# Output projection on transposed heads, rstd folded into the quantisation scale, casts moved to ScalarE, seven runs instead of eight

## The chip, the cores and the metric

One Trainium2 chip, all 8 cores. The metric is device time in microseconds of the slowest core, from one launch of the program. The cores exchange nothing. Each computes 256 of the 2048 output tokens, every eighth one, against all keys up to its own token, so all cores carry the same load.

## The reference

A layer norm, causal attention with 16 heads of 8 channels, a residual, a second layer norm, and a gated feed-forward layer whose operands are rounded to a 4-bit float grid (FP4) block by block.

```python
# x: (1, 2048, 128), Wq, Wo: (128, 128), Wkv: (256, 128); w_gate, w_up: (352, 128), w_down: (128, 352)
def attention(x):                         # x already normalised
    q = x @ Wq.T;  k, v = split(x @ Wkv.T, 2)
    q, k, v = heads(q), heads(k), heads(v)          # 16 heads of 8
    sim = einsum('bhid,bhjd->bhij', q * 8 ** -0.5, k)
    sim = where(causal_mask, -max_float, sim)
    e = exp(sim - max(sim))
    out = einsum('bhij,bhjd->bhid', e, v) / (sum(e) + 1e-8)
    return merge(out) @ Wo.T

def fp4_quant_dequant(x):                 # blocks of 16 along the last dimension
    scale = maximum(max(abs(x)) / 6.0, 1e-12)
    xn = x / scale
    return GRID[searchsorted(MID, abs(xn))] * sign(xn) * scale     # GRID = 0, .5, 1, 1.5, 2, 3, 4, 6

x = x + attention(layernorm(x))
f = layernorm(x)
gate, y = fp4_linear(f, w_gate), fp4_linear(f, w_up)
x = x + fp4_linear(silu(gate) * y, w_down)
```

## The kernel before

Everything is float32 at the end; queries and keys are split into three bf16 parts so that bf16 products add up to nearly float32 scores.

**Order of work.** The program is a list of steps. `make_orders` is a planner that runs once on the host: it gives each step a time per engine (`stages`), its prerequisites (`needs`) and a rank, simulates the engines, and hands each engine a fixed order plus a fixed bank of PSUM (7 shared banks of 512 float32) for every step that needs one. On the chip each engine runs its list strictly in order and waits on semaphores. `take` makes TensorE wait until the previous holder of the step's bank has been drained, so a late drain stops TensorE at that step and all behind it.

**Setup.** The own tokens (block `"q"`, 2 tiles of 128) and four chunks of keys (blocks 0 to 3, 4 tiles each) are loaded (`load`), normalised (`ln_stats`, `ln_rstd`, `ln_norm`), transposed (`x_T`), projected to queries or keys (`proj`) and to values (`proj_v`). Three bf16 parts of each projection are made: part 1 is a cast (L942, L952), `rest_1` subtracts it (L719, L724), part 2 is a cast (L946), part 3 another subtraction (L728). Each part goes by DMA into the tiles `QP` and `KP` (`spread`, six DMAs of 128 KB a block), which hold one pair of heads per column block.

**Attention.** The 16 heads form 4 quads. A *run* `(lo, hi, quad)` covers query groups lo to hi (8 groups of 32 queries) of one quad; a *unit* is the part of a run in one half of the queries. `score` computes scores with the queries on the partitions (L1159, masks added by L1164), and VectorE reduces each bank to its maximum (L1024); `max` negates the unit's maxima (L1031) and GpSimd splits them into three parts (L895 to L901); `max_T` puts them as three extra rows into `QP` (L1235, L982). Then `prob` computes the scores again, transposed and with the maximum subtracted (L1180), ScalarE takes the exponential (L932), GpSimd clears the masked triangle (L851), and `pv` multiplies by the values with a column of ones (L1207): per quad an accumulator of 4 heads x (8 outputs + the denominator). `acc` copies it to SBUF (L938).

**Output projection.** `out_T` transposes the accumulator of a run (L1240), VectorE adds epsilon (L1071), takes the reciprocal of 4 denominators per token (L1073) and scales (L1077). When all quads of half m (128 tokens) are there, `attn_T` transposes back (L1244, L987) and `out_proj` multiplies by Wo (L1247); L1085 adds the residual.

**Feed-forward.** `f_stats`, `f_rstd` (GpSimd, L905, L907), `f_norm` (L1095), nine steps of quantisation (`quantise`, L772 to L790: largest magnitude, scale, reciprocal, divide, take the exponent, round by adding and subtracting, scale back) in two halves, `f_T`, `gate_up` (L1260, tanh L959, L1105, L1108), nine steps on each half of the hidden row (half 0 and half 1), `h_T`, `down_0` and `down` (L1275), L1115, and the store. The FFN weights are quantised by the same nine steps (`"w"` twice, 128x352 each, and `"wd"`) and transposed (`w_T`, `wd_T`). `quant_engine` says which steps GpSimd takes.

**Warm steps.** `idle` issues products of the identity with itself, whose result nobody reads. The planner has 64 + 26 + 26 steps `warm` of three such products (L1129), which it puts where TensorE would have nothing to do; those released by `out_proj` ("x", 26) and by `gate_up` ("h", 26) of the last half are all executed, and what fits nowhere stands at the end of TensorE's list.

## Time and profile before

| what | us |
|---|---|
| median of 3 runs | 110.99 (110.61 to 112.05) |
| the profiled execution | 111.48 |
| its span, first to last instruction of the slowest core | 109.7 |
| spans of the eight cores | 107.5 to 109.7 |

The profiled execution took 1.8 us more than its span and 0.5 us more than the median. Busy times and shares are those of the slowest core. In the chain of waits each piece of time is given to the work that the end really waited for. Engine names: PE TensorE, DVE VectorE, ACT ScalarE, POOL GpSimd, SP SyncE.

### The profile page before, as it was taken

How to read it: one execution, taken by the hardware profiler on the slowest of the kernel's cores; microseconds unless marked ns; L12 is line 12 of the kernel's file. 1: busy time of each engine (PE TensorE's matmuls, PEld its weight loads, DVE VectorE, ACT ScalarE, POOL GpSimd, SP SyncE). 2: the span in 40 equal slices, each digit the busy share in tenths (PEclk: the TensorE clock that was granted, in tenths of full speed). 3: DMA queues.
4: the chain of work that ended last, by engine and by line, in shares of the span. 5: the costliest groups of instructions: out<-in, count | busy, mean ns of one | idle time of the engine just before them, and what ended most of it. 6: DMA issues, size and time to landing. Idle time of an engine off the chain costs nothing.

```text
span 109.7 us, 5480 instructions; the slowest of 8 cores (107.5 to 109.7 us)
## 1 busy us (share of the span) xinstructions
PE 97.3 (89%) x2315; PEld 76.3 (70%) x2315; DVE 91.2 (83%) x284; ACT 70.1 (64%) x160; POOL 50.9 (46%) x162
## 2 busy tenths in 40 slices
PE   2969999989978998699999999979899797929997
PEld 2958777757657774576776667868668565919896
DVE  4838999698999999999999999999957706994941
ACT  3970347937846967299998798969898773002220
POOL 7553659736968644501561144616662250209000
PEclk9999999999999999999999999999999999999999
DMA  1986085898630200000000000000000000000000
GB/s 22 256 254 197 3 215 160 254 269 215 182 106 0 54 9 6 0 6 0 6 0 6 6 0 6 6 6 6 6 0 6 6 0 0 6 0 0 6 24 24
DMA packets 4823, 6.38 MB, mean 58 GB/s; under 512 B 640, under 2 KB 3712, under 8 KB 4800
## 3 DMA queue, kind: packets, MB, share of 16 engines
q1 hardware_dynamic: 4032, 4.21, 14.1%
q0 software_dynamic: 480, 1.31, 4.2%
q10 hardware_dynamic: 288, 0.52, 2.0%
q8 instruction: 18, 0.29, 1.1%
q14 instruction: 5, 0.04, 0.1%
HBM read 1.98 MB, written 0.13 MB: 19 GB/s over the span
## 4 chain that ended last, share of the span: by engine, by line
DVE 49%; PE 35%; DMA 7%; issue 3%; ACT 3%; POOL 1%; SPq 0%; ACTq 0%
DVE part_max L1024 37%; DMA x_sb<-x_keys 7%; PE ps L1129 6%; PE ps L1207 5%; PE ps L1180 5%; PE ps L1226 4%; PE ps L1230 3%; PE ps L1260 2%; PE ps L1275 2%; DVE stats L1042 2%; PE ps L1220 1%; PE ps L1159 1%; DVE neg_max L1031 1%; ACT probs L932 1%; DVE xn L1052 1%
## 5 line engine op out<-in xcount | busy, mean ns | idle before, releaser
L932 ACT ACTIVATE probs<-ps 128x384 f32<-128x384 f32 (+6 forms) x104 | 42.8, 453 | 8.6 <-PE ps L1180 6.2
L1024 DVE TENSOR_REDUCE part_max<-ps 128x1 f32<-128x512 f32 (+2 forms) x74 | 44.2, 669 | 0.4 <-PE ps L1159 0.4
L1180 PE MATMUL ps<-QP,KP 128*32 128x256 bf16 (+11 forms) x704 | 34.8, 249 | 1.0 <-issue 0.7
L1159 PE MATMUL ps<-KP,QP 128*32 128x512 bf16 (+1 forms) x320 | 28.6, 360 | 1.1 <-DVE part_max L1024 0.6
L1207 PE MATMUL ps<-probs,V 128*9 128x128 f32 (+11 forms) x704 | 27.9, 248 | 0.6 <-POOL probs L851 0.6
L851 POOL TENSOR_SCALAR_AFFINE_SELECT probs<-probs 128x64 f32<-128x64 f32 (+1 forms) x72 | 18.6, 270 | 18.2 <-ACT probs L932 17.0
L1180 PEld LDWEIGHTS ps<-QP,KP 128*32 128x32 bf16 x704 | 18.6, 96 | 7.0 <-DVE part_max L1024 1.8
L1129 PE MATMUL ps<-ident_b 128*128 128x128 bf16 x298 | 20.7, 230 | 2.0 <-POOL ident_b L838 2.0
L1129 PEld LDWEIGHTS ps<-ident_b 128*128 128x128 bf16 x298 | 19.6, 104 | 2.7 <-POOL ident_b L838 2.0
L1207 PEld LDWEIGHTS ps<-probs,V 128*9 128x9 f32 x704 | 16.0, 90 | 3.7 <-POOL probs L851 0.9
L1159 PEld LDWEIGHTS ps<-KP,QP 128*32 128x32 bf16 x320 | 9.8, 95 | 4.3 <-DVE part_max L1024 1.2
L1164 PE MATMUL ps<-strip_mask,ident_b 128*32 128x256 bf16 x128 | 8.9, 272 | 0.0
L982 ACT CAST QP<-ps 3x512 bf16<-3x512 f32 (+1 forms) x10 | 4.9, 494 | 3.2 <-PE ps L1235 3.0
L895 POOL CAST neg_parts<-neg_max 128x4 bf16<-128x4 f32 (+1 forms) x10 | 2.3, 226 | 9.2 <-DVE neg_max L1031 9.2
L1226 PE MATMUL ps<-xn_T,wa 128*128 128x512 f32 (+1 forms) x10 | 5.1, 596 | 0.2
L1235 PE MATMUL ps<-ident_b,neg_parts 128*3 128x128 bf16 x32 | 3.4, 218 | 2.0 <-DVE part_max L1024 1.7
L860 POOL TENSOR_TENSOR rstd<-var_eps,minus_half 128x4 f32<-128x4 f32 (+1 forms) x5 | 5.0, 1002 | 0.4
L946 ACT CAST parts<-qk_rest 128x512 bf16<-128x512 f32 x5 | 3.1, 618 | 3.3 <-DVE qk_rest L719 2.3
L1230 PEld LDWEIGHTS ps<-wa,xn_T 128*128 128x128 f32 x32 | 4.2, 193 | 1.4 <-issue 1.4
L882 POOL DMA_DIRECT2D KP<-parts x8 | 4.5, 561 | 0.6 <-ACT parts L952 0.6
L1220 PE MATMUL ps<-ident,xn 128*128 128x128 f32 x18 | 3.6, 297 | 1.1 <-DVE xn L1052 1.1
L1052 DVE TENSOR_SCALAR xn<-x_sb,mean_var,rstd 128x128 f32<-128x128 f32 x16 | 4.5, 351 | 0.1
(106 smaller groups left out, 128.7 us busy)
## 6 DMA issues: line engine op xcount, KB each, us to landing
KP<-parts SPq DMA_DIRECT2D x16, 128.0 KB, 2.8
...
```

What stands on the lines that cost most here:

```text
L851: nc.gpsimd.affine_select(out=newest, in_=newest, compare_op=ALU.is_ge, fill=0.0, base=CORES - 1, pattern=[[0, heads], [CORES, SUB]], chan ...
L860: nc.gpsimd.tensor_tensor(rstd[:, k, 0:t], var_eps[:, k, 0:t], minus_half[:, 0:t], ALU.pow).then_inc(rstd_done, 1)
L932: nc.scalar.activation(probs[:, i % P_RING, 0:n], ps[:, bank_of[step], 0:n], ACT.Exp).then_inc(prob_done, 1)
L1024: ins = nc.vector.tensor_reduce(maxima[:, slots[0]:slots[-1] + 1:slots[-1] - slots[0] or 1], pieces, AX_X, ALU.max)
L1052: nc.vector.tensor_scalar(xn[:, n, t], tokens[:, t], mean_var[:, n, t, 0:1], rstd[:, n, t:t + 1], ALU.subtract, ALU.mult).then_inc(xn_done, 1)
L1129: pe.matmul(ps[:, ACC_BANK, OWN:OWN + P], ident_b[:], ident_b[:], start=True, stop=True, skip_group_check=True)
L1159: mm = pe.matmul(ps[GROUP * h:GROUP * (h + 1), slot, col:col + w], QP[:, 2 * g + k, head, GROUP * r:GROUP * (r + 1)], KP[:, 2 * g + k, k0: ...
L1164: mm = pe.matmul(ps[GROUP * h:GROUP * (h + 1), slot, col - STRIP:col], ident_b[:, 0:GROUP], strip_mask[:], start=False, stop=True, skip_gr ...
L1180: mm = pe.matmul(tile[c:c + GROUP, k * w:(k + 1) * w], KP[:, pair, kt * P + c:kt * P + c + GROUP], QP[:, pair, :, subs.start * SUB:subs.st ...
L1207: mm = pe.matmul(ps[rows:rows + DH + 1, ACC_BANK, end - n:end], V1[:, kt, g * QUAD + h, :], probs[:, i % P_RING, h % heads * n:(h % heads ...
L1226: mm = pe.matmul(bank[:, 0:w], wq if a[0] == "q" else wk, xn_T[:, n, 0:w], start=True, stop=True)
L1230: mm = pe.matmul(bank[:, t * P:(t + 1) * P], xn_T[:, n, t * P:(t + 1) * P], wv, start=True, stop=True)
```

## The change

1. **Output projection transposed.** `acc` adds epsilon while it copies (ScalarE, with a bias). `norm_out` replaces `out_T`: one product with `den_rows` puts each head's denominator on all 32 rows of the head, VectorE takes the reciprocal of that whole tile from PSUM (128 partitions x 128 or 256 columns) and multiplies the accumulator by it. The result is already the left operand of the projection: `proj_0` and `out_proj` add the four quads' products with `wo_in`, a copy of Wo padded with zero rows, loaded by its own DMA. `attn_T` and its copy are gone.
2. **rstd folded in.** `f_norm` only subtracts the mean and divides by 6; f_rstd comes in as the scalar of steps 1 and 3 of the quantisation, with one more small operation on GpSimd.
3. **Splitting on TensorE.** `rest_1` and the subtraction of part 3 are gone: the projection stays in its bank, TensorE adds minus the cast part by a bf16 product with `minus_ident_b`, and the next part is again a cast from the bank. All 15 casts but one (chunk 0, part 3) are on ScalarE. The head scale moves into `wq_heads`.
4. **Normalising chunks 2 and 3 on ScalarE**, with a bias computed by VectorE.
5. **Masks of two leftover strips in one product** of 512 columns.
6. **Seven runs**: (2,8,2) and (0,2,2) become (0,8,2); 9 units, 73 banks of scores instead of 10 and 74.
7. **Loads**: chunks 1 to 3 wait for chunk 0 and all go by SP; the FFN weights and Wo are loaded after the last spread of chunk 3. GpSimd's queue issues 18 spreads instead of 10.
8. **Planner**: other constants, priority by the length of the way to the end plus a bias instead of the table of ranks, two banks for `prob` instead of one, weights quantised behind unit 7 (`WEIGHTS_BEHIND = len(UNITS) - 2`) and three of their nine steps on GpSimd (6, 7, 8).

```diff
-W_SLACK = 1.5
+W_SLACK = 0.7886
-RUNS = [(0, 2, 3), (0, 2, 2), (0, 4, 1), (0, 4, 0), (2, 8, 2), (2, 8, 3), (4, 8, 0), (4, 8, 1)]
+RUNS = [(0, 2, 3), (0, 4, 0), (0, 4, 1), (2, 8, 3), (0, 8, 2), (4, 8, 0), (4, 8, 1)]
-WEIGHTS_BEHIND = len(UNITS) - 1
-POOL_JOBS = {"w": (8,), "wd": (), "x": (), "h": (6, 7, 8)}
+CASTS_ON_VEC = ((0, 2),)
+NORM_ON_ACT = (2, 3)
+WEIGHTS_BEHIND = len(UNITS) - 2
+POOL_JOBS = {"w": (6, 7, 8), "wd": (), "x": (8,), "h": (6, 7, 8), "last h": ()}
...
+    if kind == "norm_out":
+        n = len(segs_done(a[0]))
+        return ("pe", 0.05 + 0.22 * n), ("vec", 0.2 + 0.22 * n)
...
-    if kind == "load" and a[0] in ACT_LOADS and eng == "act":
+    if kind == "load" and eng == "sp" and a[0] not in ("q", 0):
+        return after("load", 0, extra=CHUNK_LATENCY[0])
     if kind == "load_wf" and eng == "sp":
-        return after("load", CHUNKS - 1, by="sp")
+        return [need for r, _ in spreads(CHUNKS - 1) for need in after("spread", CHUNKS - 1, r)]
...
+        def cast(eng, copy, step):
+            kind, b = step
+            part = ("proj", "part_2", "part_3").index(kind)
+            if kind == "proj":
+                eng.wait_ge(shared_filled, filled(step))
+            else:
+                eng.wait_ge(rest_filled, rest_no[step] + 1)
+            copy(parts[:, block_no(b), part], ps[:, bank_of["proj", b]]).then_inc(cast_done[kind][cast_engine(b, part)], 1)
...
             elif i == 1:
-                ins = unit.tensor_scalar(scale, amax, 1.0 / 6.0, 1e-12, ALU.mult, ALU.max)
+                sixth = f_rstd[:, job[1]:job[1] + 1] if of_x else 1.0 / 6.0
+                ins = unit.tensor_scalar(scale, amax, sixth, 1e-12, ALU.mult, ALU.max)
...
-                    nc.scalar.copy(acc_sb[:, g, GROUP * lo:GROUP * hi],
-                                   ps[:, ACC_BANK, 0:GROUP * (hi - lo)]).then_inc(acc_drained, 1)
+                    nc.scalar.activation(acc_sb[:, g, GROUP * lo:GROUP * hi], ps[:, ACC_BANK, 0:GROUP * (hi - lo)],
+                                         ACT.Identity, bias=den_eps[:]).then_inc(acc_drained, 1)
...
-                elif kind == "out_T":
+                elif kind == "norm_out":
...
-                    nc.vector.tensor_scalar(den[:, run, 0:n], heads[:, :, :, DH], DEN_EPS, None, ALU.add).then_inc(den_done, 1)
-                    nc.vector.reciprocal(rden[:, run, 0:n], den[:, run, 0:n]).then_inc(rden_done, 1)
+                    nc.vector.reciprocal(rden[:, g, cols], ps[:, bank_of[step], 0:n]).then_inc(rden_done, 1)
                     vec.wait_ge(rden_done, out_no[step] + 1)
-                    for i, s in enumerate(segs):
-                        ins = nc.vector.tensor_tensor(
-                            attn[:, s, g * QUAD * DH:(g + 1) * QUAD * DH].rearrange("p (h d) -> p h d", d=DH),
-                            heads[:, i, :, 0:DH], rden[:, run, i].unsqueeze(2).broadcast_to([P, QUAD, DH]), ALU.mult)
-                    ins.then_inc(shared_drained["vec"], 1)
+                    nc.vector.tensor_tensor(attn[:, g, cols], acc_sb[:, g, cols], rden[:, g, cols],
+                                            ALU.mult).then_inc(shared_drained["vec"], 1)
...
-                    vec.wait_ge(f_rstd_done, m + 1)
-                    nc.vector.tensor_scalar(fx[:, m], x1[:, m], f_mean_var[:, m, 0:1], f_rstd[:, m:m + 1],
+                    vec.wait_ge(f_means_done, m + 1)
+                    nc.vector.tensor_scalar(fx[:, m], x1[:, m], f_mean_var[:, m, 0:1], 1.0 / 6.0,
...
+                elif kind in ("part_2", "part_3"):
+                    wait_cast(pe, b, part)
+                    pe.wait_ge(idents_ready, 2)
+                    pe.matmul(ps[:, bank_of["proj", b]], minus_ident_b[:], parts[:, block_no(b), part], start=False, stop=True,
+                              skip_group_check=True).then_inc(rest_filled, 1)
...
+                    elif kind == "norm_out":
+                        mm = pe.matmul(bank[:, 0:len(segs) * P], den_rows[:], acc_sb[:, g, segs[0] * P:(segs[-1] + 1) * P],
+                                       start=True, stop=True)
+                    elif kind in ("proj_0", "out_proj"):
+                        for run in runs_done:
+                            mm = pe.matmul(bank[:, 0:D], attn[:, g, m * P:(m + 1) * P], wo_in[:, g],
+                                           start=(run == runs_of(m)[0]), stop=(kind == "out_proj"), skip_group_check=True)
```

The planner's new order is best seen at three places. Source lines in the rows of the changed kernel are its own: 1042 is the score reduction (1024 before), 1049 the negated maximum (1031), 784 to 804 the steps of the quantisation (772 to 790), 1094 and 1096 the reciprocal and the multiplication of `norm_out`, 1176 and 1182 scores and masks, 1198 `prob` (1180), 1225 `pv` (1207), 1269 `max_T` (1235), 1276 the product of `norm_out`, 1316 `down` (1275), 1146 the warm products (1129).

**VectorE, the last unit of scores.** Before:

```order
57 L1024 TENSOR_REDUCE part_max<-ps 128x1 x12
58 L1024 TENSOR_REDUCE part_max<-ps 128x2
59 L1031 TENSOR_REDUCE neg_max<-part_max 128x4
60 L772 TENSOR_REDUCE q_scale<-wgu_in 128x22 x2
61 L774 TENSOR_SCALAR q_scale<-q_scale 128x22 x2
62 L776 RECIPROCAL q_scale<-q_scale 128x22 x2
63 L779 SCALAR_TENSOR_TENSOR q_a<-wgu_in,q_scale 128x352 x2
```

and now:

```order
50 L787 TENSOR_SCALAR q_scale<-q_scale 128x22 x2
51 L789 RECIPROCAL q_scale<-q_scale 128x22 x2
52 L793 SCALAR_TENSOR_TENSOR q_a<-wgu_in,q_scale 128x352
53 L1042 TENSOR_REDUCE part_max<-ps 128x1 x2
54 L793 SCALAR_TENSOR_TENSOR q_a<-wgu_in,q_scale 128x352
55 L1042 TENSOR_REDUCE part_max<-ps 128x1 x3
...
62 L798 TENSOR_SCALAR q_m<-q_m 128x352
63 L1042 TENSOR_REDUCE part_max<-ps 128x1 x2
64 L1042 TENSOR_REDUCE part_max<-ps 128x2
65 L1049 TENSOR_REDUCE neg_max<-part_max 128x4
66 L1094 RECIPROCAL rden<-ps 128x256
67 L1096 TENSOR_TENSOR attn<-acc_sb,rden 128x256
```

Six steps on each half of the gate and up weights moved from behind the last maximum to between the last reductions, and the first `norm_out` follows the last maximum directly; three more stand behind it (rows 68 to 73).

**TensorE, from the last scores to the maxima of the last unit (`max_T`).** Before:

```order
243 L1159 MATMUL ps<-KP,QP 32x256 x4
244 L1164 MATMUL ps<-strip_mask,ident_b 32x256 x4
245 L1180 MATMUL ps<-QP,KP 32x160 x8
246 L1207 MATMUL ps<-probs,V 9x192 x4
...
258 L1180 MATMUL ps<-QP,KP 32x256 x8
259 L1207 MATMUL ps<-probs,V 9x80 x4
260 L1207 MATMUL ps<-probs,V 9x64 x4
261 L1235 MATMUL ps<-ident_b,neg_parts 3x128 x4
```

and now:

```order
255 L1176 MATMUL ps<-KP,QP 32x256 x8
256 L1182 MATMUL ps<-strip_mask,ident_b 32x512 x4
257 L1198 MATMUL ps<-QP,KP 32x96 x8
258 L1276 MATMUL ps<-acc_sb,den_rows 128x256
259 L1276 MATMUL ps<-acc_sb,den_rows 128x128 x2
260 L1276 MATMUL ps<-acc_sb,den_rows 128x256
261 L1225 MATMUL ps<-probs,V 9x128 x8
...
264 L1198 MATMUL ps<-QP,KP 32x32 x8
265 L1225 MATMUL ps<-probs,V 9x128 x8
266 L1269 MATMUL ps<-ident_b,neg_parts 3x128 x4
```

Four products of `norm_out` moved in ahead of `max_T`. By the planner's table of banks, the `prob` of row 264 takes the bank of the first of them and `max_T` the bank of the second; two of the last run's `prob` take those of the third and fourth.

**TensorE, the end of its list.** Before:

```order
349 L1267 MATMUL ps<-ident,hg 88x128 x2
350 L1275 MATMUL ps<-wd_T,hq_T 88x128 x2
351 L1129 MATMUL ps<-ident_b 128x128 x3
352 L1275 MATMUL ps<-wd_T,hq_T 88x128 x2
353 L1129 MATMUL ps<-ident_b 128x128 x27
```

and now:

```order
316 L1146 MATMUL ps<-ident_b 128x128 x12
317 L1308 MATMUL ps<-ident,hg 88x128 x4
318 L1146 MATMUL ps<-ident_b 128x128 x6
319 L1316 MATMUL ps<-wd_T,hq_T 128x128 x4
320 L1146 MATMUL ps<-ident_b 128x128 x102
```

The number of warm products behind the last product of `down` goes from 27 to 102.

## Rows read from the trace of the kernel before

**Rows 1.** The page: span, busy time by engine, and the chain's shares.

```profile
span 109.7 us, 5480 instructions; the slowest of 8 cores (107.5 to 109.7 us)
PE 97.3 (89%) x2315; PEld 76.3 (70%) x2315; DVE 91.2 (83%) x284; ACT 70.1 (64%) x160; POOL 50.9 (46%) x162
...
DVE 49%; PE 35%; DMA 7%; issue 3%; ACT 3%; POOL 1%; SPq 0%; ACTq 0%
```

**Rows 2.** The chain of waits: start, length in us, what.

```profile
1.25 7.30 DMA x_sb<-x_keys
...
27.40 4.29 DVE part_max L1024 x7
...
62.37 7.79 DVE part_max L1024 x13
...
70.18 0.18 DVE neg_max L1031
...
71.99 0.52 ACT QP L982
...
107.42 1.51 PE ps L1129 x27
```

**Rows 3.** Busy us by window, instruction counts in brackets; clock, DMA share, GB/s.

```profile
5.00:10.00 5.00, 4.08 (x51) 3.49 (x50) 2.74 (x17) 2.84 (x2) 1.65 (x7) 1.00 0.94 258
...
30.00:40.00 10.00, 8.75 (x310) 6.54 (x314) 9.90 (x20) 6.42 (x21) 6.86 (x28) 1.00 0.18 49
40.00:50.00 10.00, 8.63 (x291) 6.17 (x279) 9.93 (x19) 7.21 (x19) 3.62 (x17) 1.00 0.02 5
50.00:60.00 10.00, 10.00 (x285) 7.03 (x288) 9.89 (x21) 9.31 (x24) 4.24 (x20) 1.00 0.01 3
60.00:70.00 10.00, 9.95 (x324) 7.18 (x319) 9.97 (x18) 8.49 (x21) 3.76 (x18) 1.00 0.02 5
```

**Rows 4.** Timeline of the setup: start, length in us, engine, line, operation.

```profile
5.01 0.49 DVE L1042 BATCH_NORM_STATS2 stats<-x_q 128x6 f32<-128x128 f32 x2
...
8.57 0.87 DVE L1042 BATCH_NORM_STATS2 stats<-x_sb 128x6 f32<-128x128 f32 x4 [0.92 <-DMA x_sb<-x_keys]
...
11.52 1.12 DVE L1052 TENSOR_SCALAR xn<-x_sb,mean_var,rstd 128x128 f32<-128x128 f32 x4
...
13.79 0.58 ACT L967 COPY xn_T<-ps 128x512 f32<-128x512 f32 x1
...
23.47 1.02 DVE L1024 TENSOR_REDUCE part_max<-ps 128x1 f32<-128x512 f32 x2
```

**Rows 5.** Groups by shape: busy us, mean ns of one.

```profile
L932 ACT ACTIVATE probs<-ps 128x512 f32<-128x512 f32 x22 | 12.4, 602 | 1.4 <-PE ps L1180 1.0
...
L776 DVE RECIPROCAL q_scale<-q_scale 128x22 f32<-128x22 f32 x3 | 0.7, 261 | 0.0
...
L776 DVE RECIPROCAL q_scale<-q_scale 128x4 f32<-128x4 f32 x4 | 0.6, 178 | 0.0
...
L779 DVE SCALAR_TENSOR_TENSOR q_a<-fx,q_scale 128x64 f32<-128x64 f32 x4 | 0.7, 218 | 0.0
...
L779 DVE SCALAR_TENSOR_TENSOR q_a<-wgu_in,q_scale 128x352 f32<-128x352 f32 x2 | 0.9, 504 | 0.0
```

**Rows 6.** Timeline of VectorE and GpSimd behind the last maximum.

```profile
70.27 0.94 DVE L772 TENSOR_REDUCE q_scale<-wgu_in 128x22 f32<-128x352 f32 x2
...
73.56 0.95 DVE L786 TENSOR_TENSOR q_a<-q_a,q_m 128x352 f32<-128x352 f32 x2
...
75.03 1.74 POOL L790 TENSOR_TENSOR wgu_in<-q_a,q_scale 128x352 f32<-128x352 f32 x2 [3.20 <-DVE q_a L788]
```

**Rows 7.** Timeline of the tail.

```profile
90.35 0.27 ACT L938 COPY acc_sb<-ps 128x128 f32<-128x128 f32 x1 [0.25 <-PE ps L1207]
...
93.32 0.29 DVE L1085 TENSOR_TENSOR x<-ps,x_q 128x128 f32<-128x128 f32 x1
...
107.45 0.29 DVE L1115 TENSOR_TENSOR y_sb<-ps,x 128x128 f32<-128x128 f32 x1 [1.93 <-PE ps L1275]
```

440 lines of the change are left out of this document (230 added, 210 removed).

## The prediction

> **What bounds the kernel now.** I read the page first, then the chain of waits from its end backwards, then the timeline at the places where the chain changes engine. The page says only that VectorE and TensorE are both nearly full [rows 1]: that is an average over stages. The chain splits the span into four. (1) To the first score reduction at 23.47 [rows 4]: loads, layer norm, projection, splitting, spreading. (2) From there to the last negated maximum, which ends at 70.35 [rows 2]: 46.9 us in which VectorE does little but reduce scores; 13 reductions take 7.79 us, 0.60 us each [rows 2], and VectorE is 99% busy in every window [rows 3]. (3) From the last maximum to the residual addition of the last half of the tokens at 93.32 [rows 7]: 23.0 us of TensorE and ScalarE on what remains of `prob` and `pv`. (4) From there 14.1 us to the end of the last product of `down`, about 107.4 [rows 2, 7]: a chain of small operations. Behind it come 27 warm products, 1.51 us, to 108.9 [rows 2], and the store, which ends the span at 109.7 [rows 1]; the store's share from the start of the last addition at 107.45 [rows 7] is 2.25 us. The profiled execution is 1.8 us over its span.
>
> The reader should see that (2) ends when VectorE has reduced its last bank, and that (3) is as long as the work that TensorE and ScalarE have put off until then. A change of order moves work between the two.
>
> **Stage 1, the first reduction: 22.5 instead of 23.5.** Ahead of chunk 0 there are now 577 KB (own tokens 128, attention weights 193, the chunk 256) and not the chunks 1 to 3 and the FFN weights as well; at the 258 GB/s of the window in which the loads ran [rows 3] that is 2.2 us, so the chunk is there at about 5, not at 8.57 [rows 4]. VectorE is busy with fills until 5.01 [rows 4] and gets two small chained operations for `den_eps` (0.5 us with their gaps), its statistics of the own tokens, two scalings of `wq_heads` (0.35), then chunk 0: from about 6.8. With the distance of before from statistics to normalising (11.52 - 8.57 = 2.95 [rows 4], less the 0.2 us in which the next block stood between) `xn` of chunk 0 starts at about 9.5, 2.0 us earlier. Part of this is lost again: ScalarE now carries the casts, all in one list. From `xn_T` of chunk 0 (about 11.2) to the first part of chunk 2 its list holds 3 copies and 8 casts of 0.6 us each (a 128x512 copy takes 0.58 [rows 4]), 4 normalisations of about 0.28 and 1.4 us of values: 9.1 us, and about 0.9 us of waiting for the projection between the first copy and the cast of it. That gives 21.2; TensorE has the values and a rest product of chunk 2 in front of the first score, 1.0 us, and the reduction starts 0.3 later: 22.5. Bounds: 21.5 if ScalarE's operations overlap in their ends, and 23.5 (nothing gained) if GpSimd's queue, 18 issues instead of 10, lets a spread of chunk 0 or the queries land late. Eight fewer subtractions and eight fewer normalisations on VectorE are worth nothing here: it waits.
>
> **Stage 2, to the last maximum: 50.7 us instead of 46.9.** VectorE: 73 reductions instead of 74, and two of the removed ones were half as wide, so -0.15; one negated maximum less, -0.17; two subtractions or `out_T` pieces that stood in between go, about -1.2; the weights' steps move in, from 70.27 to 73.56 [rows 6], +3.3, their three steps on GpSimd being off its list. Sum 48.7. That is VectorE's demand with the 0.4 us of gaps that it had. TensorE: it had some 2.7 us free between 30 and 70 [rows 3]. By the columns in the two orders, at 4 products side by side and one column per cycle at the granted 2.4 GHz (the level the rows show, 1.00), 7.6 us of `prob` and `pv` stood behind the last scores, and now 4.2: 3.4 us more fall into this stage, and five rest products. The merged masks stream as many columns as before; they save instructions, which nobody waits for. So both engines are full, and each waits for the other now and then through the three banks for scores. I add 2.0 us of such waits. Bounds 48.3 (no more waits than before) and 52.5. The last maximum is then at 22.5 + 50.7 = 73.2, 2.9 us later than before.
>
> **Stage 3, to the residual of the last half: 17.2 us instead of 23.0.** Less is left: one run of `prob` and `pv`, its 16 exponentials, about 7 us on ScalarE (nine of the 512-column ones at 0.5 to 0.6 [rows 5]), the copies of the weights 1.4 us. Here the new waits count, because TensorE goes in order. The reciprocal now runs over 128 or 256 columns. The trace has it only at 4 and 22 columns: 178 and 261 ns [rows 5], 4.6 ns per further column. An ordinary operation with two operands costs 218 ns at 64 and 504 at 352 columns [rows 5], 1.0 ns per column. Going by the reciprocal's own rows, 128 columns take 0.75 us and 256 take 1.34; the planner's table has 0.2 + 0.22 per 128 columns for reciprocal and multiplication together, which in those terms would be 0.64 for 256 where I get 1.34 + 0.42. Directly behind the last maximum VectorE has 256, 128, 128, 256 columns of this: 5.4 us in all. `max_T` of the last unit needs the bank of the second: it can start only 1.76 + 1.04 = 2.8 us after the last maximum, where it came 1.2 us after before (70.35 to 71.56, and its copy ended at 72.5 [rows 2]). GpSimd has a weight step (0.87 us, half of the 1.74 [rows 6]) in front of the maxima's parts; that is hidden by the 2.8. So the maxima are in `QP` at +3.8, the exponentials and the copies run to about +12.2, the last masks and the last eight `pv` to +13.9. Down weights: their nine steps (3.9 us) begin only at +5.4 and end at +9.4, at about the time when TensorE comes to `wd_T`, no cost. Then `acc` 0.3, the product 0.3, reciprocal and multiplication of the last quad 1.05, waits and the last projection 0.6: +16.2. Since `f_T` of the first half stands between the last two `norm_out` on TensorE and needs VectorE's 14 steps and two of GpSimd's behind the down weights, and two reciprocals queue up, I add 1.0: 17.2. Before, the same piece from the last `acc` to the addition took 93.32 - 90.35 = 3.0 [rows 7]; now it takes 3.3 and gains nothing from the transposition that is gone. If the reciprocal cost only what other operations cost, `max_T` would be 1.1 us earlier and the end another 0.8: 15.3 is the lower bound.
>
> **Stage 4: 13.7 us instead of 14.1.** Folding rstd takes GpSimd's 0.9 us out of the way, but before VectorE had other work in this gap, and the count of its operations up to `f_T` is the same: 4.8 us both times. In the last half the two halves of the hidden row now go side by side and finish 0.4 us earlier against the last product.
>
> **The end: +5.7 us of warm products.** The planner's 52 warm steps behind the last `out_proj` are fixed in number. With fewer gaps to fill, 102 products stand behind the last product of `down`. 27 of them took 1.51 us [rows 2], so 102 take 5.7. The store needs 2.25 us from there, so the end of the span passes to TensorE, at 3.4 us of pure waiting.
>
> Sum: 22.5 + 50.7 + 17.2 + 13.7 + 5.7 = 109.8, against 109.7. With 1.8 us around the span 111.6, and since the profiled execution was 0.5 over the median, **111.1 us**. The useful chain ends 3.3 us earlier than before; the warm products take it back.
>
> **Rival 1: faster, 108.2.** The wide reciprocals are no dearer per column than other operations and the engines interlock no more than before. Stage 3 is then 15.3, and stage 2 or 1 gives another 1.0. For it: the reciprocal's slope flattens a little from row to row, and VectorE's gaps in stage 2 before were near zero [rows 3]. Against: the two rows of the reciprocal. Chance 0.25, with deeper cases (107) in it.
>
> **Rival 2: slower, 114.8.** The reciprocal runs each column eight times as long as an ordinary operation: 8.4 ns, so 1.2 us for 128 columns and 2.3 for 256. Behind the last maximum VectorE then needs 9.2 us, `max_T` starts at +4.2 instead of +2.8, the fourth bank comes free at +8.6, the down weights are ready at about +12.5 with TensorE waiting at `wd_T`, and the last two quads cost 0.9 more: together +3.7. It decides from about 7 ns per column. For it: nothing in the rows; against it the 4.6 ns. Chance 0.15. The Trainium skill, in "VectorE: DVE Perf Modes", section "First, the fixed hardware budget", says that Reciprocal is an iterative divide with a repeat count of 8, not a Newton iteration. By that rule the time would be this rival's; the trace shows an operation that does cost several times an ordinary one per column, but about half of eight, at 22 columns at most.
>
> **Rival 3: stage 1 or 2 misses, 113.5.** A spread of chunk 0 or of the queries lands late behind GpSimd's longer list, so that nothing of the first microsecond is gained, and the score banks interlock for 4 us instead of 2. Chance 0.10.
>
> **Rival 4: the warm products don't end last.** Then the time would be 3.4 us lower, 107.7. They are unconditional instructions in TensorE's list, and before they ended 0.8 us short of the span's end [rows 1, 2]. Chance 0.02, counted in rival 1's.
>
> **How the numbers follow.** The forecast's own case, 109.5 to 112.7, has 0.50. A measurement of this kernel can tell about 2% from no change, that is 108.8 and 113.2. Faster by over 2%: rival 1 without its upper edge, 0.24. Slower by over 2%: rival 2 whole and half of rival 3 and the forecast's edge, 0.22. Within: 0.54. The range must leave out no more than a tenth on each side: 107.6 to 114.8.
>
> **What the profile of the changed kernel would show.** First reduction at 21.5 to 23.5; the last negated maximum at 72 to 74.5, with VectorE's idle time in between put down to score products of TensorE; reciprocals of 128 and 256 columns with means of 0.75 and 1.34 us, and TensorE or its weight loads waiting at `max_T` for VectorE's `attn`; the last `down` product ending 3 us earlier than before, 102 warm products of 5.7 us behind it and the chain ending in them. The prediction is wrong if the reciprocal is far from 4.6 ns, or if VectorE's waits in stage 2 come to 4 us or to nothing.

## The result: 6% slower, and the profile after

| | before | after |
|---|---|---|
| median of 4 runs, us | 111.41 (110.61 to 112.05) | 118.45 (117.86 to 119.07) |
| ratio of the runs | | 1.0636, 95% interval 1.0539 to 1.0733 |
| profiled execution, span of its slowest core | 109.7 | 116.1 |

The prediction was 111.1 with a range to 114.8, so it missed by 7.35 us. Ratios use only executions in which both halves of the chip ran alike, and the profiled execution of the last experiment (e13) is not one of them, so its stage lengths are to be read with care. The page of the changed kernel, its span, the busy shares of TensorE and VectorE in 40 slices, the granted clock, and the shares of the chain of waits, answers to [rows 1]:

```profile
span 116.1 us, 5294 instructions; the slowest of 8 cores (114.6 to 116.1 us)
PE 103.7 (89%) x2222; PEld 80.2 (69%) x2222; DVE 90.0 (78%) x255; ACT 70.0 (60%) x163; POOL 56.9 (49%) x178
...
PE   2999998999999899998999999939999860699999
DVE  5869480198999999976989999999997579869100
PEclk9999999999999999999999999995999999558999
...
PE 65%; DVE 22%; ACT 5%; POOL 4%; issue 4%; POOLq 0%; DVEq 0%
```

The reader should see that VectorE no longer carries the chain (22% where it was 49%), that TensorE is idle for one slice near 97 us, and that its clock falls behind it. The chain of waits, start and length in us, answers to [rows 2]:

```profile
74.54 1.67 DVE rden L1094
...
90.69 0.43 PE ps L1276 x2
91.15 0.97 DVE rden L1094
92.14 0.29 DVE attn L1096
92.43 0.88 DVE rden L1094
93.33 0.30 DVE attn L1096
93.68 0.50 PE ps L1287 x2
94.21 0.30 DVE x L1102
...
99.76 0.27 ACT fxq_T L1006
100.17 2.68 PE ps L1301 x8
102.85 2.87 PE ps L1146 x30
...
110.14 5.70 PE ps L1146 x102
```

The profiled execution took 117.86 us, 1.8 more than its span as before, but this time it was the fastest of the four and not 0.5 us over the median. So 1.1 of the 7.35 us are no stage's: they are the distance between the profiled execution and the median. The stages account for 6.3 us of span.

The chain enters the wide reciprocals as soon as the last maximum is out, passes two more of them ahead of the last residual addition, meets a `gate_up` of 2.68 us, and ends in 102 warm products.

The slowest core alone misleads here, and did so in the prediction: all eight cores run the same program, so each profile gives every stage eight times. Below, stage lengths are the median of the eight cores, with stage 4 taken to the start of the last addition of `y_sb` (it starts 0.03 us behind the last `down`), and "rest" what is left of the span. The medians of a row come from different cores and need not add up to the median of the span.

| kernel | first reduction | stage 2 | stage 3 | stage 4 | rest | span |
|---|---|---|---|---|---|---|
| before | 22.33 | 46.88 | 21.78 | 14.17 | 2.29 | 108.6 |
| after | 22.90 | 51.17 | 19.44 | 15.89 | 5.91 | 115.4 |

Before, the slowest core had its first reduction at 23.47 [rows 4] and a stage 3 of 22.97, 1.1 and 1.2 us over the median. Stage 1 was thus not shortened: it is 0.6 longer. Stage 2 gives back more (4.3 us) than stage 3 gains (2.3), and stage 4 and the rest add 5.3. For stage 4 the median flatters the kernel before: three of its cores took 15.7 to 15.8 us there (more below), and by the mean of the eight cores the stage grew by 1.0 us (14.7 to 15.7), not 1.7.

### The profile page after: what moved, and what is told of

Its sections match the earlier page's. It is cut to its first block, busy times and chain, and to the rows that moved or that the text cites. A ratio compares the mean times of both kernels' runs of the same rounds, so it can differ in the third digit from the quotient of the medians.

```text
span 116.1 us, 5294 instructions; the slowest of 8 cores (114.6 to 116.1 us)
## 1 busy us (share of the span) xinstructions
PE 103.7 (89%) x2222; PEld 80.2 (69%) x2222; DVE 90.0 (78%) x255; ACT 70.0 (60%) x163; POOL 56.9 (49%) x178
## 4 chain that ended last, share of the span: by engine, by line
PE 65%; DVE 22%; ACT 5%; POOL 4%; issue 4%; POOLq 0%; DVEq 0%
PE ps L1146 15%; PE ps L1225 12%; PE ps L1176 11%; PE ps L1198 10%; DVE part_max L1042 10%; DVE rden L1094 4%; PE ps L1301 2%; PE ps L1182 2%; PE ps L1316 2%; PE ps L1258 2%; PE ps L1269 2%; PE ps L1264 2%; PE ps L1287 1%; ACT xn L963 1%; PE ps L1234 1%
## 5 line engine op out<-in xcount | busy, mean ns | idle before, releaser
L1042 DVE TENSOR_REDUCE part_max<-ps 128x1 f32<-128x512 f32 (+1 forms) x73 | 44.9, 676 | 3.9 <-PE ps L1182 2.2
L955 ACT ACTIVATE probs<-ps 128x512 f32<-128x512 f32 (+9 forms) x100 | 37.5, 489 | 9.8 <-PE ps L1225 5.9
L1198 PE MATMUL ps<-QP,KP 128*32 128x256 bf16 (+14 forms) x672 | 30.9, 258 | 1.4 <-DVE attn L1096 1.3
L1225 PE MATMUL ps<-probs,V 128*9 128x128 f32 (+13 forms) x672 | 28.0, 261 | 1.1 <-issue 0.8
L716 ACT CAST parts<-ps 128x512 bf16<-128x512 f32 x14 | 8.1, 583 | 4.8 <-PE ps L1258 2.5
L907 POOL DMA_DIRECT2D KP<-parts x14 | 7.6, 543 | 3.7 <-ACT parts L716 3.6
L1094 DVE RECIPROCAL rden<-ps 128x128 f32<-128x128 f32 (+1 forms) x6 | 7.3, 1217 | 1.2 <-PE ps L1276 1.2
L1182 PE MATMUL ps<-strip_mask,ident_b 128*32 128x256 bf16 (+1 forms) x100 | 8.2, 302 | 0.0
L800 POOL TENSOR_TENSOR q_a<-q_a,q_m 128x352 f32<-128x352 f32 (+1 forms) x4 | 3.0, 763 | 4.7 <-DVE q_m L798 4.7
L1258 PE MATMUL ps<-xn_T,wa 128*128 128x512 f32 x8 | 4.5, 641 | 0.1
```

The costliest lines, as they stand in the source:

```text
L716: copy(parts[:, block_no(b), part], ps[:, bank_of["proj", b]]).then_inc(cast_done[kind][cast_engine(b, part)], 1)
L907: pool.dma_start(dst[r:MAX_ROW:PRODUCTS], parts[:, block_no(b), which[r]]).then_inc(qk_spread_2[b], 16)
L955: nc.scalar.activation(probs[:, i % P_RING, 0:n], ps[:, bank_of[step], 0:n], ACT.Exp).then_inc(prob_done, 1)
L1042: ins = nc.vector.tensor_reduce(maxima[:, slots[0]:slots[-1] + 1:slots[-1] - slots[0] or 1], pieces, AX_X, ALU.max)
L1094: nc.vector.reciprocal(rden[:, g, cols], ps[:, bank_of[step], 0:n]).then_inc(rden_done, 1)
L1182: mm = pe.matmul(ps[GROUP * h:GROUP * (h + 1), slot, col - masked:col], ident_b[:, 0:GROUP], strip_mask[:, 0:masked], start=False, stop=Tr ...
```

## The experiments

All times are medians, ratios are against the kernel before on the same chip. Line numbers of the changed kernel are those of the profile shown above.

### The two costs at the end

```diff
 e1                 if (a[0] != "start" or not values_seen) and n_pe < last_product:
 e2                 if a[0] != "start" or not values_seen or n_pe > last_proj:
 e3                 both conditions
```

`n_pe` is the step's place in TensorE's list, `last_proj` that of `out_proj` and `last_product` that of `down` of the last half.

> The changed kernel without the 102 warm products that stand behind the last product of down on TensorE. Theory: they are pure cost, since the store ends about 2.3 us behind the last down and they end 5.7 us behind it. The time falls by 3.4 us, from 118.4 to about 115.0, with the last down product still at about 110.1. Rival: they keep something going that the store needs (or the span's end hangs on another engine), and less than 1 us comes back.

> The changed kernel with the 38 warm steps of the group start that stand behind the last output projection in TensorE's list executed (114 products more; 78 of them between that projection and f_T of the last half). The warm products at the end stay. Theory: the idle TensorE between 95.4 and 99.3 lets the granted clock fall to 0.50 up to 105, and this is worth 2.2 us in stage 4; covered, the clock stays at 1.00, the eight products of gate_up take about 1.4 us and not 2.7, and the time is about 116.2. Rival: the low clock only slows warm products, or the extra products stand in the way of f_T by as much as they save; the time stays within 0.5 us of 118.4.

> Both edits together: the warm steps behind the last output projection executed, none behind the last product of down. Theory: the two costs lie in different stages and add, 118.4 - 3.4 - 2.2 = 112.8, still a little above the kernel before. Rival: they share a cause, and it is no better than the better one of the two, about 115.

| kernel | time | ratio (interval) | stage 2 | stage 3 | stage 4 | rest |
|---|---|---|---|---|---|---|
| e1, no warm products at the end | 114.62 | 1.0275 (1.020 to 1.035) | 51.55 | 19.38 | 15.82 | 2.29 |
| e2, covered | 117.20 | 1.0508 (1.045 to 1.057) | 51.07 | 19.41 | 15.15 | 5.91 |
| e3, both | 114.04 | 1.0216 (1.017 to 1.027) | 51.19 | 19.51 | 15.15 | 2.26 |

The tail is confirmed: the rest shrinks by 3.6 us and the time by 3.8. The two costs lie in different stages, as expected, but e3 is only 0.6 us below e1. The clock is confirmed in kind and not in size: 2.2 us of stage 4 were expected and 0.7 came. In the changed kernel TensorE did nothing between 95.4 and 99.3, and then ran slowly. By window: busy us of TensorE, weight loads, VectorE, ScalarE, GpSimd, then the granted clock:

```profile
95.00:97.00 2.00, 0.37 (x3) 0.10 (x1) 1.86 (x9) 0.44 (x2) 1.14 (x3) 1.00 0.00 0
97.00:99.00 2.00, 0.00 (x0) 0.00 (x0) 2.00 (x16) 0.00 (x0) 0.00 (x0) 0.85 0.00 0
99.00:101.00 2.00, 1.28 (x4) 1.05 (x5) 2.00 (x13) 0.27 (x1) 0.00 (x0) 0.50 0.00 0
101.00:103.00 2.00, 2.00 (x11) 1.85 (x10) 0.91 (x4) 0.43 (x2) 1.85 (x4) 0.50 0.00 0
103.00:105.00 2.00, 2.00 (x22) 2.00 (x21) 1.73 (x9) 0.21 (x1) 1.14 (x3) 0.50 0.00 0
```

0.50 is the lower of the two levels, 1.2 GHz. Covered (e2), the clock stays at 1.00 and the timeline has `gate_up` at 1.43 us where it took 2.68, and the first `tanh` starts 6.95 us behind the last residual addition, 0.56 us earlier than in the changed kernel (7.51):

```profile
100.19 1.43 PE L1302 MATMUL ps<-wgu_T,fxq_T 128*128 128x176 f32 x8
...
101.06 0.32 ACT L978 ACTIVATE th<-ps 128x176 f32<-128x176 f32 x1 [1.02 <-PE ps L1302]
```

VectorE still has 12.1 us of its own work in this stage, so the 1.2 us of the product are worth 0.7 in stage 4. What is more telling: covered, all eight cores take 15.15; uncovered they take 15.2 to 16.2, and the time is that of the slowest. The gap is 3.9 us in every core and the clock falls in every core, but in five cores (15.9 to 16.2 us) it stays low about twice as long as in the other three (3, 5 and 7, 15.2 us): not only whether it falls but also how long it stays low decides what a gap costs. The Trainium skill, in "TensorE: Matmul & The Clock Gate", section "HAM oscillation — how this bites in real kernels", describes the same: a wait between groups of products lets the gate throttle again, and the next group starts cold. By that rule the uncovered gap had to cost something, and the trace agrees.

The same gap was then opened in the kernel before.

```diff
-                    if a[0] != "start" or not values_seen:
+                    if (a[0] != "start" or not values_seen) and not (a[0] == "x" and a[1] < 17):
```

> The kernel before without the 51 warm products that fill TensorE's idle time behind the last projection; nothing else differs. Theory: the same clock loss as in the changed kernel, whose cores took 0.8 us more in stage 4 in the median with the gap open, and those with the longest low clock 1.0; cores of the kernel before whose clock fell there took 15.7 instead of 14.15. So stage 4 grows by 0.8 to 1.6 us in most cores and the time by about 1, to 112.4. Rival: the gap costs nothing in this kernel, as its gate_up and transpositions would wait for VectorE anyway: within 0.4 us.

It took 113.02, ratio 1.0071 (1.0024 to 1.0118). Stage 4 went from 14.17 to 16.38 in the median, more than expected, and the time by only 0.8 (by the mean of the eight cores the stage grew by 1.6, from 14.7 to 16.3; the profiled execution, 113.87, was the slowest of ten). The two don't conflict: the kernel before already loses this way in part of its cores. In its 52 executions beside the experiments, 4.4 of 8 cores in the mean have a granted clock below full speed, and in 51 of them the slowest core is one of these. In the ten executions of e8 all eight cores have it. Its gap after the 51 warm products is 2.1 us, and in three of eight cores of the profiled execution (2, 4 and 5) the clock fell behind it and stage 4 took 15.7 to 15.8 and not 14.15; here core 2, TensorE's busy time and the clock:

```profile
95.00:99.00 4.00, 3.16 (x17) 0.60 0.00 0
```

In e8 the gap is 5.0 us.

### The reciprocals

```diff
 e4 -  nc.vector.reciprocal(rden[:, g, cols], ps[:, bank_of[step], 0:n]).then_inc(rden_done, 1)
 e4 +  nc.vector.tensor_copy(rden[:, g, cols], ps[:, bank_of[step], 0:n]).then_inc(rden_done, 1)
 e5 +  norm = nc.vector.tensor_copy if run < 5 else nc.vector.reciprocal
```

> The changed kernel with a plain copy in place of the reciprocal of the denominators (left out: the division of the attention output, so that it is scaled by the denominators). Everything else, the order and the waits too, is the same. Theory: the wide reciprocals (0.95 and 1.75 us where a copy takes about 0.2 and 0.35) hold max_T of the last unit back by 2 us, let TensorE's clock fall once behind that, and stand once more in front of the last projection (0.75 each). Together 3 to 4 us: about 115. Rival: TensorE's and ScalarE's own work sets stage 3, and less than 1 us comes back.

> The changed kernel with a copy in place of the reciprocal for the four norm_outs behind the last maximum only (left out: their division); the last two runs keep the reciprocal. With copies everywhere stage 3 took 15.4 us where it took 19.4. Theory A, the block behind the last maximum carries the loss, because max_T of the last unit and three prob banks wait for it: stage 3 is 16.9 to 17.2 (the last two reciprocals, in two queued pieces, cost 1.5 to 1.8), the time about 116. Theory B, the two in front of the last projection carry it: stage 3 stays at 18.5 or more, the time at 117.5.

The price, from the groups by shape of the changed kernel:

```profile
L1094 DVE RECIPROCAL rden<-ps 128x128 f32<-128x128 f32 x4 | 3.8, 951 | 1.2 <-PE ps L1276 1.2
L1094 DVE RECIPROCAL rden<-ps 128x256 f32<-128x256 f32 x2 | 3.5, 1748 | 0.0
...
L789 DVE RECIPROCAL q_scale<-q_scale 128x22 f32<-128x22 f32 x3 | 0.7, 270 | 0.0
```

(1748 - 951) / 128 is 6.2 ns per column. The trace of the kernel before could have said so. It has the reciprocal not only at 4 and 22 columns, as the prediction says, but also at 8 and 11:

```profile
L776 DVE RECIPROCAL q_scale<-q_scale 128x11 f32<-128x11 f32 x4 | 0.8, 218 | 0.0
L1073 DVE RECIPROCAL rden<-den 128x4 f32<-128x4 f32 x4 | 0.7, 178 | 0.1
...
L1073 DVE RECIPROCAL rden<-den 128x8 f32<-128x8 f32 x2 | 0.4, 204 | 0.1
```

From 4 to 8 columns that is 6.5 ns per column, from 4 to 11 it is 5.7, from 11 to 22 only 3.9. Four short rows that disagree like this give a range for the slope, 4 to 6.5 ns, and no single value.

In e4 the copy of 128 columns takes 283 ns and of 256 columns 0.41 us, so the reciprocal costs 0.67 and 1.34 us more. Measured, e4: 114.56, ratio 1.0267 (1.0203 to 1.0332), stage 3 15.41 and every other stage within 0.3 us of the changed kernel; the reciprocals cost 4.0 us. e5: 115.90, ratio 1.0320 (1.0238 to 1.0401), stage 3 16.68 (16.9 to 17.2 expected by theory A). The four behind the last maximum thus carry 2.8 of the 4.0, theory A; the other 1.2 stand between the last `acc` and the residual addition (3.36 us, with copies 2.16). How they do it is in the timeline of the changed kernel. TensorE, going in order, waits for banks that VectorE's `norm_out` holds, twice by the name of VectorE's `attn`:

```profile
74.45 1.75 DVE L1094 RECIPROCAL rden<-ps 128x256 f32<-128x256 f32 x1
76.23 0.43 DVE L1096 TENSOR_TENSOR attn<-acc_sb,rden 128x256 f32<-128x256 f32 x1
76.58 0.94 DVE L1094 RECIPROCAL rden<-ps 128x128 f32<-128x128 f32 x1
76.72 0.23 PE L1198 MATMUL ps<-QP,KP 128*32 128x32 bf16 x8 [1.30 <-DVE attn L1096]
77.56 0.29 DVE L1096 TENSOR_TENSOR attn<-acc_sb,rden 128x128 f32<-128x128 f32 x1
77.91 0.27 PE L1269 MATMUL ps<-ident_b,neg_parts 128*3 128x128 bf16 x1 [0.52 <-DVE attn L1096]
78.29 1.91 PE L1225 MATMUL ps<-probs,V 128*9 128x128 f32 x32
80.19 1.59 PE L1198 MATMUL ps<-QP,KP 128*32 128x256 bf16 x27
81.04 2.06 ACT L955 ACTIVATE probs<-ps 128x512 f32<-128x512 f32 x4 [1.93 <-PE ps L1198]
```

`max_T` comes 3.4 us behind the last maximum, where 2.8 was predicted, and then 32 `pv` products of the run before stand between it and the first `prob` of the last run, so that ScalarE's wide exponentials begin at +6.5, where +3.8 was predicted. That backlog was not in the prediction. In this core the clock fell here too (0.50 from 78 to 81), which stretches the 32 products; in the four cores whose clock held the exponentials begin at +5.1. For the stage that is nearly free: in the same profile the four cores where it fell took 19.54 us for stage 3 in the mean, and the four where it did not 19.43.

### One number in the planner

```diff
     if kind == "norm_out":
         n = len(segs_done(a[0]))
-        return ("pe", 0.05 + 0.22 * n), ("vec", 0.2 + 0.22 * n)
+        return ("pe", 0.05 + 0.22 * n), ("vec", 0.3 + 0.95 * n)
```

> The changed kernel with both warm edits (covered behind the last projection, none behind the last down), and with the planner's price of norm_out on VectorE set from 0.2 + 0.22 per 128 columns to the measured 0.3 + 0.95. The planner then gives max_T of the last unit a bank that no norm_out holds, and the prob tiles wait for norm_outs later. Theory: the wait of max_T is what the wrong price costs; stage 3 falls from 19.4 by about 2 us and the time from 114.0 to about 112. Rival: the same VectorE work stands in the same stretch and only changes place, the four reciprocals are 5.4 us in any order and the tail behind them is as long; less than 0.7 us comes back.

> The changed kernel with both warm edits, and in addition the three warm steps (9 products) directly ahead of f_T of the last half and the three directly ahead of its first h_T left out, since both times the products ended about 0.4 us behind the VectorE step that the transposition waits for. Theory: stage 4 falls from 15.15 by 0.4 to 0.8, the time from 114.0 to 113.4. Rival: the gap that opens lets the granted clock fall in some cores and nothing is won.

> The three repairs together: the measured price of norm_out in the planner, the warm products behind the last projection, none behind the last down, and none in the 9 places directly ahead of f_T and of the first h_T of the last half. Theory: the repairs lie in different places and add, 111.15 less the 0.5 that the last of them was worth alone: 110.6, about 1% below the kernel before. Rival: with the new order those products are no longer in the way, and it stays at 111.1.

> The changed kernel with the price of norm_out alone corrected; the warm steps as the change has them. Theory: what the price was worth between the two other kernels (stage 3 shorter by 2.4 us, stage 4 by 0.5) comes here too: 118.45 - 2.9 = 115.5, with stage 3 at 17.1. Rival: with TensorE idle behind the last projection the clock falls and takes more of it back: 116.5 or above.

| kernel | time | ratio (interval) | stage 2 | stage 3 | stage 4 | rest |
|---|---|---|---|---|---|---|
| e6, price and both warm edits | 111.15 | 0.9897 (0.982 to 0.997) | 51.29 | 17.12 | 14.62 | 2.27 |
| e7, both warm edits, trimmed | 113.52 | 1.0104 (1.002 to 1.018) | 51.22 | 19.49 | 14.43 | 2.29 |
| e9, all repairs | 110.62 | 0.9941 (0.991 to 0.998) | 51.14 | 17.11 | 14.24 | 2.27 |
| e10, price alone | 115.37 | 1.0345 (1.026 to 1.043) | 51.29 | 17.11 | 16.49 | 4.57 |

The reciprocals in e6 are the same ones and as long as before, and four of them again follow the last maximum. What differs is the order: the banks, TensorE's list, and VectorE's too (the four stand as 256, 256, 128, 128 columns, the last two no longer side by side, and five of the down weights' nine steps come behind the first half's residual). Its timeline:

```profile
75.35 0.17 DVE L1049 TENSOR_REDUCE neg_max<-part_max 128x4 f32<-128x16 f32 x1
75.44 1.75 DVE L1094 RECIPROCAL rden<-ps 128x256 f32<-128x256 f32 x1
...
76.93 0.22 PE L1270 MATMUL ps<-ident_b,neg_parts 128*3 128x128 bf16 x1
```

```profile
78.64 4.95 ACT L955 ACTIVATE probs<-ps 128x512 f32<-128x512 f32 x10 [0.70 <-PE ps L1199]
```

`max_T` now comes 1.4 us behind the end of the last maximum and no longer waits for VectorE; the exponentials begin at +3.1. The last `acc` begins at +13.7, where it was +16.1, and with copies in place of the four reciprocals (e5) +13.3: in this order the four cost 0.4 us where they cost 2.8. From `acc` to the residual addition nothing changed (3.4 us). So the order is worth 2.4 of the reciprocals' 4.0 us, and this was lost by the planner's belief that a `norm_out` costs 0.42 or 0.64 us. That it was lost through `max_T`'s bank above all is read from the timelines; no run moved that bank alone.

e10 changes the price and nothing else, and has the same 17.11. Its time, 115.37, fits the 115.5 expected by luck: stage 4 did not shrink by 0.5 us but grew by 0.6, and the rest shrank by 1.3, as 78 warm products stand at the end where 102 stood. TensorE's gap behind the last projection is 4.45 us there, the clock falls to 0.50 in all eight cores, and against e6 this costs 1.9 us in stage 4.

Trimming is worth 0.7 us of stage 4 in e7 and 0.4 in e9: a warm product that is still running when VectorE is ready is in the way. e9 is the fastest version found. It beats the kernel before by 0.6% and, by the two ratios, the changed one by 7.7 us; that is a small gain over before, clear only because its interval ends at 0.998.

### What sets stage 2

```diff
 e12 -WEIGHTS_BEHIND = len(UNITS) - 2
 e12 +WEIGHTS_BEHIND = len(UNITS) - 1
 e14 -  data = wgu_in[:, job[1] * INNER:(job[1] + 1) * INNER]
 e14 +  data = wgu_in[:, job[1] * INNER:job[1] * INNER + 2 * BLOCK]
 e15 -  if masked:
 e15 +  if False:
 e16 -  mm = pe.matmul(ps[..., slot, col - masked:col], ident_b[:, 0:GROUP], strip_mask[:, 0:masked], ...)
 e16 +  mm = pe.matmul(ps[..., slot, col - 16:col], ident_b[:, 0:GROUP], strip_mask[:, 0:16], ...)
 e17  e14 and e16
 e18  e15, and ahead of SyncE's load of the FFN weights: sp.wait_ge(score_reduced, 40)
```

e14 to e18 stand on e9, e12 on e6 (it also makes `down_0` wait for the down weights in both halves).

> As the corrected order (measured price, both warm edits), but the FFN weights' quantising waits for the last maximum again, as in the kernel before; down_0 waits for the transposed down weights in both halves, since the order of the halves changes. Theory: stage 2 is VectorE's demand plus about 2 us of waits, so the 3.3 us of weight steps leave it: 51.3 becomes 48 to 48.5. Rival: TensorE sets stage 2 and VectorE waits instead: 50 or more. Stages 3 and 4 get the steps back, at least 3 us of them.

> The three repairs together, same order of every instruction, but the quantising of the gate and up weights touches 32 of the 352 columns of each job (left out: the quantising of the rest of them). VectorE's twelve steps, 4.0 us of its work in stage 2, become about 1.8. Theory T, TensorE sets stage 2 (busy 50.0 of 51.0 us there): it stays within 0.4 us of 51.15. Theory V, the sum of the prediction, VectorE's work plus waits: it shrinks by about 2 us, to 49.

> The three repairs together, same order, without the mask products behind the score products (left out: the mask in the scores from which the maxima are taken; the mask of the probabilities stays). They are 96 of TensorE's products in stage 2, four side by side, one group every 0.11 us: about 2.6 us of its time. Theory T: stage 2 shrinks by 1.5 to 2.6 us, to about 49, and VectorE's idle time in it (3.5 us) falls. Theory V: VectorE has as much work as ever, and stage 2 stays within 0.4 us of 51.15.

> The three repairs together, same order and same number of instructions, with each mask product 16 columns wide where it is 128 to 256 (left out: most of the mask in the scores from which the maxima are taken). In the kernel without mask products each core had one gap of 0.9 to 2.9 us in TensorE's list near 37 us, in which it waited for nothing the profile shows, and without that gap its stage 2 was 50.0 to 50.1. Theory: the gap comes from where the instructions stand in the stream, so with all of them there it is gone, and 2.0 us less of TensorE's work give about 50.1. If VectorE alone set the stage, 51.1 again.

> As the one with thin mask products, and the gate and up weights quantised in 32 of 352 columns as well (both parts left out as said of the single ones). Alone they were worth 0.3 us (VectorE) and perhaps 1.1 (TensorE). Theory, the two engines stand nearly level in this stage and hand the bound to each other: both together give more than the sum, 2.5 us or more, stage 2 about 48.5. Rival, TensorE alone sets it: 50.0, as with the thin mask alone.

> The kernel without mask products (left out: the mask in the scores for the maxima), with the FFN weights' load on SyncE's queue held back behind the 40th reduction, so that no load runs between 33 and 40 us. Theory: TensorE's gap near 37 us is its instructions coming late behind that load, and it disappears; stage 2 is 50.0 in all cores. Rival: the gap has nothing to do with the load and stays at 0.9 to 2.9 us.

| kernel | time | ratio (interval) | stage 2 | stage 3 | stage 4 |
|---|---|---|---|---|---|
| e9, to compare with | 110.62 | 0.9941 (0.991 to 0.998) | 51.14 | 17.11 | 14.24 |
| e12, weights behind the last maximum | 120.00 | 1.0773 (1.070 to 1.084) | 50.67 | 18.61 | 22.54 |
| e14, VectorE -1.8 us | 110.00 | 0.9842 (0.977 to 0.992) | 50.85 | 16.84 | 14.25 |
| e15, no mask products | 112.74 | 1.0122 (1.005 to 1.019) | 52.46 | 17.54 | 14.25 |
| e16, thin mask products | 110.33 | 0.9888 (0.985 to 0.993) | 51.07 | 17.09 | 14.25 |
| e17, e14 and e16 | 110.04 | 0.9885 (0.982 to 0.995) | 50.47 | 17.41 | 14.25 |
| e18, no mask products, late load | 110.00 | 0.9861 (0.982 to 0.990) | 50.44 | 17.54 | 14.25 |

e12 is to be read against e6, on which it is built: 2.9 us of VectorE's busy time leave stage 2 (48.4 to 45.5) and it shrinks by 0.6, from 51.29. Stages 3 and 4 lose 9.4 us; the planner also exchanged the two halves of the tokens there, so that loss isn't taken apart here. e14 left the order alone, and says what happens: of VectorE's busy time in the stage 1.8 us go (48.4 to 46.6), and at 66 us, behind the shortened steps, it waits for a score product for 1.30 us, where e9 had 0.20 at that place:

```profile
64.56 0.19 DVE L793 SCALAR_TENSOR_TENSOR q_a<-wgu_in,q_scale 128x32 f32<-128x32 f32 x1
66.05 1.29 DVE L1042 TENSOR_REDUCE part_max<-ps 128x1 f32<-128x512 f32 x2 [1.30 <-PE ps L1178]
```

Theory T got its number right (51.14 to 50.85), but e16 gives it no support: with less work on TensorE the stage didn't shrink either. The thin products aren't as cheap as their columns, 172 ns each where 256 columns took 272, and TensorE's busy time fell by 1.4 us (50.0 to 48.6) where 2.0 were expected. So neither engine alone sets this stage: VectorE (48.4 of 51.1 us busy) and TensorE (50.0) are both within 3 us of full, and what is taken from one is waited for at the other. But two level engines are not the whole of it either. In e17 each has 1.8 us less to do and the stage shrinks by 0.7, not by the 2.5 expected; what holds the rest wasn't found. One part is a third engine: TensorE there waits 0.9 us for GpSimd's parts of the maxima, where it waited 0.4 in e9.

e15 gave a surprise: 1.3 us more with 1.9 us less of TensorE's busy time. Every core had one gap at the same place in TensorE's list, before a `prob` product, put down to no wait at all; the waits of the core with the longest, and its timeline's windows around it (clock, DMA share and GB/s at the end):

```profile
PE ps L1200 <- issue: 2.9, 1, 2.9
```

```profile
36.00:37.00 1.00, 1.00 (x40) 0.76 (x30) 1.00 (x3) 0.74 (x4) 0.81 (x4) 1.00 0.93 334
37.00:38.00 1.00, 0.17 (x10) 0.00 (x0) 1.00 (x2) 0.95 (x3) 0.26 (x1) 1.00 0.25 83
38.00:39.00 1.00, 0.00 (x0) 0.00 (x0) 0.09 (x1) 0.20 (x1) 0.26 (x1) 1.00 0.00 0
39.00:40.00 1.00, 0.00 (x0) 0.00 (x0) 0.00 (x0) 0.00 (x0) 0.00 (x0) 0.86 0.00 0
```

The loads of the FFN weights (528 KB) and of the output weights behind them in SyncE's queue run just ahead of it, at 334 GB/s. With them held back (e18) seven of the eight cores have no such gap there and one has 0.27 us, and stage 2 is 50.44, 2.0 us less.

How the load does it can be read from the DMA packets. The trace has a queue whose packets are of the kind "instruction", 16 KB each:

```profile
q8 instruction: 17, 0.28, 1.1%
```

In e15 one of these packets starts in each core within the last microsecond of the weights' load, between 35.1 and 38.2 us, and TensorE goes on 1.2 to 1.6 us after the packet has landed, in all eight cores, however long it had stood (core 5: landed 36.2, on at 37.6, gap 0.9; core 6: landed 38.6, on at 40.0, gap 2.9). In e18 the same packet starts at 33.2 to 34.9 us, when TensorE is still some 65 to 100 products short of the place where it stops in e15. So the gap is TensorE waiting for its own instructions, which came late behind the load. The trace doesn't name the engine of this queue; that it is TensorE's is read from the timing, which fits in all eight cores. The place in the list matters too: the gap stood at one instruction in all cores, at different times.

The load is not needed for every such stop, nor is a removed product. e17, with all products in place, has one of 0.92 us in core 4 and one of 0.43 in core 7, and e18 one of 0.60 in core 3 at 40.6 us, where the DMA moves 0 to 16 GB/s; these too end 1.3 to 1.6 us after an instruction packet. And since e9 was not run with the late load, the 0.7 us by which e18 is below e9 are the mask products and the load together.

### The normalisations back on VectorE

```diff
-NORM_ON_ACT = (2, 3)
+NORM_ON_ACT = ()
```

> As the three repairs together, but VectorE normalises chunks 2 and 3 as before, not ScalarE. Theory: the first reduction comes late because ScalarE's four normalisations (1.65 us for a chunk) stand in front of a cast; it comes 0.5 to 1.0 us earlier than 22.9, at about 22.2. The rest is a new order and may lose it again. Rival: GpSimd's rstd and the transfers set it, and the first reduction stays at 22.9.

It took 115.35, ratio 1.0271 (1.0112 to 1.0430). The first reduction came at 22.41, 0.55 us earlier than in e9 (in the earliest core 22.16, where no core of any kernel with ScalarE's normalisations is ahead of 22.74), so ScalarE's normalisations do hold stage 1 back; but stage 2 took 54.7 us, with the same kind of gap in TensorE's list, 0.9 to 2.5 us by core, each ending 0.8 to 1.5 us after an instruction packet has landed. In the changed kernel, ScalarE in front of the first reduction:

```profile
16.33 1.65 ACT L963 ACTIVATE xn<-x_sb,norm_bias,rstd 128x128 f32<-128x128 f32 x4 [0.27 <-DVE norm_bias L1076]
17.88 0.56 ACT L716 CAST parts<-ps 128x512 bf16<-128x512 f32 x1
```

## Why the prediction was wrong, step by step

- **Stage 1, 22.5, measured 22.93 in the slowest core.** The chunk did land early: `xn` of chunk 0 starts at 8.87, and 9.5 was predicted. It is ScalarE's list that was mis-sized: four normalisations take 1.65 us, not 1.1. And the gain of 1.0 us was measured against a core that was late by itself; in the median the stage went from 22.33 to 22.90.
- **Stage 2, 50.7, measured 51.6.** VectorE's work, 48.3 without the gaps of before, came out at 48.5 busy in that core; its idle time, 2.4 with those gaps, at 3.1. The sum nearly held, but its picture of one bound with waits added was too simple. TensorE's share was underrated: its busy time in the stage rose by 5.8 us (44.2 to 50.0), where the prediction counted 3.4 and five rest products, and e14, e16 and e17 show two engines that are nearly level. Price of the miss 0.9.
- **Stage 3, 17.2, measured 19.7.** This is the largest miss. Its frame was right: with ordinary copies for the reciprocals (e4) it is 15.4, against the lower bound of 15.3, and the piece behind the last `acc` took 3.36 us where 3.3 was predicted. Two terms failed, both ahead of that `acc`.
  - The first is the reciprocal's price, 4.6 ns per column from [rows 5], measured 6.2; with the measured lengths the prediction's own sum puts `max_T` at +3.4, as measured, and so gives 0.6 of the 2.5 us.
  - The second, and larger, is what the delayed `max_T` holds up: the prediction has the exponentials begin 1.0 us behind `max_T`, the trace 1.7 us behind it where the clock held and up to 3.1 where it fell, with a backlog of `pv` in between that was left out. From their start to the last `acc` the cores whose clock held need 11.0 us where 10.1 were predicted; these 0.9 us are not taken apart.
  - For all six reciprocals together the prediction had 1.9 us over an ordinary operation and the runs 4.0 (e4), 2.4 of them through the order (e6, e10). That 17.1 is also what e6 measured is chance: it is another order of work.
  - The slope was taken from 22 columns to 256, from a difference of 83 ns, with two rows of the same trace (8 and 11 columns) overlooked. Two sums of the prediction are also off: its own prices give 5.6 us and not 5.4 for the block of four with their multiplications (measured 7.1), and for rival 2 8.4 and not 9.2.
  - Rival 2's 8.4 ns, an estimate from an ordinary operation's row and the repeat count of 8 in the Trainium skill's "VectorE: DVE Perf Modes", section "First, the fixed hardware budget", was too high; the trace lies between it and the rows used, somewhat nearer the rows. So rival 2 was right that the reciprocals behind the last maximum would do the damage and wrong about their price.
- **Stage 4, 13.7, measured 16.0 (median 15.9).** Three terms failed. The clock, 0.7 to 0.8, was missed outright; the prediction counted the warm products at the end and never asked which gap they had been taken from. The planner had put "start" steps there, which the kernel doesn't execute at that point. The warm products in the way cost 0.7 (e7). And the 0.4 us that the last half was to save did not come: with the clock held and the products in the way trimmed (e7), the hidden row's steps take 5.4 us and the piece from the last of them to the last addition 2.0, where the kernel before has 5.3 and 1.9. The stretch up to `f_T`, 4.8 in the prediction, is 4.9: that term held, although four `gate_up` operations of the first half (1.35 us of VectorE's time) moved into it. The other 0.3 us are spread over small pieces.
- **The end, 5.7.** This term held: 102 products, 5.70 us, and they end last; without them 3.8 us come back (e1), where 3.4 was the forecast.

The misses of stages 1 and 2 alone would have stayed within the range. What broke it are stages 3 and 4, 4.7 of the 6.3 us by which the span missed; the other 1.1 us of the time are the profiled execution's place among the four.
